# Gate rows of a mixture of experts spread through DRAM, with the transfers and GpSimd's steps placed by the same merge as the engines' steps

## The chip, the cores and the metric

One core of one Trainium2 chip runs the whole program. The metric is the device time of one execution in microseconds (us), lower is better. In the profile the engines are called PE (TensorE, matmuls), PEld (its weight loads), ACT (ScalarE), DVE (VectorE), POOL (GpSimd) and SP (SyncE, which here only issues transfers).

## The reference

A batch of 64 images of 224x224 goes through a stack. Only the last line of each mixture of experts concerns the change.

```python
tok = patches @ conv_w + conv_b                   # 196 patches per image, plus 2 class tokens = 198
for i in range(4):                                # tower: 8 heads of 16, MLP of 256
    h = h + attention(layernorm(h)); h = h + mlp(layernorm(h))
h = layernorm(h)
h = h + retention_softmax(layernorm(h))           # q k^T / sqrt(128) + decay mask
x = layernorm(h)                                  # mixture 0: 8 experts, hidden 512, top 2
h = h + layernorm(x + sum_e gate[token, e] * (gelu(x' W1[e] + b1[e]) @ W2[e] + b2[e]))
h = h + linear_attention(layernorm(h))            # q, k of unit length, decay, no softmax
x = layernorm(h)                                  # mixture 1: 8 experts, hidden 256, top 2
h = h + sum_e gate[token, e] * (relu(x W1[e] + b1[e]) @ W2[e] + b2[e])
```

`gate[token, e]` is zero but for the token's two best experts. The kernel computes all eight experts for every token and weighs them.

## The kernel before

Data stands transposed: 128 partitions are the features, and the free dimension holds the 396 tokens of two images. Such a pair is a unit of work. Two units, A and B (the `groups`), are in flight at once, each with its own four PSUM banks (`psA`, `psB`) and SBUF tiles (`hA`, `zA`, `workA`, ...). A loop of two iterations holds eight rounds each, and in one round each group takes one pair through the whole stack: 2 x 8 x 2 pairs of images are 64 images.

The order is written by a planner at build time. `stream()` lists the steps of one group for eight rounds, each with its engine and the steps that it follows. `TIMES` gives each step a latency, a time on its engine, and a bonus (`favour`). `merged()` goes through two copies of this list, one for A and one for B, and at each point takes the step that can start first, with ties within a margin broken by the longest path ahead plus the bonus. Its result `ORDER` is the program: each engine's block walks it and emits its own steps in that order, with waits on semaphores. An engine cannot pass over a step that waits.

A mixture (`moe_ops`) works like this. `gate` makes the logits (99 tokens on the partitions, 8 experts free), `top` and `gates` on DVE make the two weights, and `gates` ends by splitting them into three bf16 parts in the tile `cc`. `gateT` turns `cc` into `psum`, and ACT's `ct_read` copies that into `ct` (bf16, 128 partitions, of which rows e, 32+e and 64+e hold the parts of expert e). For each of 8 experts `e`:

- `up` (L973) multiplies by W1 into PSUM bank 0 or 1, ACT's `hid_tanh` or `hid_relu` (L1121) reads it into one of four `hid` buffers, and `down` (L996) multiplies by W2 into bank 2 or 3. Each expert has four such steps in mixture 0 and two in mixture 1.
- `spread` (L980) multiplies `ct` by a constant tile `expertb` that has ones in the rows of expert e. The result is the gate row of that expert in all 128 partitions. It takes a turn in banks 0 and 1, and ACT's `spread_read` (L1132) copies it into `cb`, one of two buffers (`G.q`).
- DVE's `term` (L1302) computes `(down + b2) * cb`, and `acc` (L1307) adds it up. `down` of expert e waits for `term` of expert e-2.

Images are loaded by SP: after the linear attention of a round has written `h` (L1336) for the last time, the 12 transfers of the next pair (`load_images`, L533) go out. `spread_columns` (L542, two copies on POOL) reorders the pixels for the next round's `conv`. In the kernel before SP and POOL are not placed by the planner: each takes its position from a step of PE:

```python
elif op == "gate" and n == 1:                       # POOL
    spread_columns(pool, G, XWAIT * (rnd + 1), NB * rnd)
...
if op == "gate" and n == 1:                         # SP
    sp.wait_ge(groups[g].s["h"], counts["h"])
    load_images(sp, groups[g], ...)
```

POOL also zeroes the padding of `keys` after `conv` (L1354), for which ACT's `k_read` (L1055) of the first layer waits, and does `k_fix` (L1361) in each layer's `qkv`, which DVE's `k_low` (L1186) needs. The maxima of the scores are eight `max` steps (L1194) on DVE.

Of the kernel before, what the change touches and what calls it, by code (L numbers as in the profile page):

```python
# [16 lines left out]
ALU = mybir.AluOpType  # L17
# [7 lines left out]
TT = TOK // 2  # L25
NB = 2
# [14 lines left out]
LH = 4  # L41
TW = 3 * TT
# [15 lines left out]
def constants():  # L58
# [9 lines left out]

    k = np.arange(D)
    c["expert"] = np.stack([np.repeat(((k % 32 == e) & (k < 96))[:, None], D, 1) for e in range(E)], 1).astype(np.float32)  # L70
# [17 lines left out]
class Group:  # L88
# [10 lines left out]
    "attn": {"av": (0.879, 0.81, 2138.4), "exp": (0.493, 0.38, 1903.7), "o_sum": (0.372, 0.271, -2748.7),  # L99
        "o_read": (0.335, 0.215, -4423.5), "o_scale": (0.354, 0.272, -4785.2), "proj": (0.499, 0.428,  # L100
        -1074.3), "proj_add": (0.412, 0.33, -3259.2), "rsum": (0.769, 0.695, 8498.1), "st": (0.61,
        0.425, -8311.6)},
    "conv": {"conv": (2.817, 2.653, 4146.1), "conv_h": (0.362, 0.302, 842.1)},
    "linear": {"av": (0.88, 0.81, 2673.6), "decay": (1.044, 0.964, -9362.2), "floor": (0.57, 0.48, -6049.7),
        "k_scale": (0.57, 0.487, -6706.2), "norm": (0.828, 0.665, 7245.9), "o_read": (0.5, 0.4,
        -4468.9), "proj": (0.853, 0.689, -4170.4), "proj_add": (0.566, 0.506, -3067.8), "q_scale":
        (0.554, 0.477, -4944.2), "qk": (0.828, 0.665, -5874.9), "qk_square": (0.5, 0.38, -4278.9),
        "rnorm": (1.189, 1.097, 294.8), "st": (0.655, 0.456, 2330.8), "v": (1.036, 0.873, -7270.1),
        "v_read": (0.597, 0.497, 9696.1)},
    "ln_full": {"center": (0.828, 0.665, 316.8), "center_read": (0.891, 0.776, -8113.2), "rstd": (1.081, 0.993,  # L110
        6297.2), "scale": (0.566, 0.484, -3663.7), "stat": (0.828, 0.665, 15331.5)},
    "ln_h": {"rstd": (0.734, 0.664, -2158.2), "scale": (0.36, 0.271, -3039.9), "square": (0.36, 0.258,
        2316.9), "stat": (0.5, 0.43, 9999)},
    "ln_z": {"rstd": (1.081, 0.994, -3076.6), "scale": (0.556, 0.474, -3751.8), "square": (0.522, 0.423,
        6242), "stat": (0.828, 0.665, -5934.8)},
    "mlp": {"fc1": (0.498, 0.338, 1806.8), "fc2": (0.498, 0.335, -2741.9), "fc2_add": (0.423, 0.363,
        -8293.4), "gelu": (0.591, 0.475, 8775.8)},
    "moe": {"acc": (0.57, 0.478, 2257.3), "ct_read": (0.5, 0.38, -9653.9), "down": (0.828, 0.665, -15230.5),
        "gap_exp": (0.206, 0.112, 1701.7), "gate": (0.785, 0.641, -7341.8), "gateT": (0.34, 0.175,
        -3704.9), "gates": (2.548, 2.473, 7833.7), "hid_relu": (0.59, 0.472, -6126.6), "hid_tanh":  # L120
        (0.59, 0.473, -11414.7), "spread": (0.331, 0.167, 1941.6), "spread_read": (0.497, 0.38,
        -2517.4), "term": (0.628, 0.545, -901.5), "top": (1.349, 1.262, -1674.4), "up": (0.828, 0.665,
        -10355.5)},
    "moe0_out": {"affine": (0.705, 0.608, -575.2), "out_add": (0.571, 0.511, 2490.1), "rstd": (1.082, 1.112,
        6663.3), "scale": (0.566, 0.506, 1760.2), "square": (0.532, 0.439, 7022.5), "stat": (0.932,
        0.769, 3315.5), "sum_z": (0.551, 0.468, -6146.1)},
    "moe1_out": {"out_add": (0.57, 0.51, -5073.8), "out_read": (0.597, 0.497, -9899.1), "out_turn": (0.637,
        0.474, 6212.1)},
    "qkv": {"k_low": (0.627, 0.544, -7264.5), "k_read": (0.677, 0.563, -8043.9), "max": (0.968, 0.885,
        -8917.6), "max_parts": (0.569, 0.399, -10897.5), "max_rows": (0.519, 0.364, -5772.9), "q_mask":  # L130
        (0.665, 0.565, 641.3), "q_shift": (0.618, 0.537, -6879.7), "q_both": (0.629, 0.541, -6080.5),
        "qk": (0.828, 0.665, -7679.8), "smax": (0.423, 0.301, 4604.2), "k_fix": (0.675, 0.656, -2543.1),
        "v": (1.036, 0.966, 1713.7), "v_read": (0.627, 0.477, -2251.5)},
    "retention": {"av": (1.509, 1.347, -7307.4), "exp": (0.741, 0.631, -5486.5), "max": (0.559, 0.477, -3730.2),
        "max_parts": (0.379, 0.319, 2406.8), "o_scale": (1.174, 1.114, 4542.8), "probsum": (1.505,
        1.344, 1776.1), "q_read": (0.49, 0.38, 873.3), "q_round": (0.366, 0.306, -4944.5), "qk": (0.829,
        0.758, -8531.4), "rsum": (1.017, 0.913, -3309.7), "smax": (0.51, 0.349, -749.2), "st": (1.462,
        1.298, 101.8), "v": (1.036, 0.872, -2081.5), "v_read": (0.597, 0.497, 4788.5)},
    "tower_out": {"tower_out": (0.682, 0.622, 6866.4)},
}  # L140


def normalized_by_image(add, after):
# [20 lines left out]
def conv_ops(add, last, n):  # L164
    return [add("dve", "conv_h", b, add("pe", "conv", b, last)) for b in range(NB)]
# [95 lines left out]
def moe_ops(add, last, n):  # L261
# [8 lines left out]
    def bank_free():  # L270
        return ring[-2:-1]
# [1181 lines left out]
```

## Time and profile before

| | |
|---|---|
| three runs | 7073.02, 7079.87, 7093.62 us (median 7079.87) |
| profiled execution | 7082.89 us, of which the span from first to last instruction is 7081.2 us |
| mean granted clock of PE | 0.986 of full speed |
| PE busy | 6207.9 us, 88% |
| ACT busy | 4989.3 us, 70% |
| DVE busy | 3665.8 us, 52% |
| POOL busy | 549.2 us, 8% |
| queue of SP and loads (q1) | 91.13 MB, 10.3% of 16 DMA engines |

The profile is one execution. Busy shares are means over stages with different limits, and a matmul's end is modelled, so two matmuls in a row overlap in it: the distance of their starts is what one costs. A timeline row with "x2" merges two instructions. Each full fp32 matmul of 396 columns appears as two instructions.

### The profile page before, as it was taken

How to read it: one execution, taken by the hardware profiler on the slowest of the kernel's cores; microseconds unless marked ns; L12 is line 12 of the kernel's file. 1: busy time of each engine (PE TensorE's matmuls, PEld its weight loads, DVE VectorE, ACT ScalarE, POOL GpSimd, SP SyncE). 2: the span in 40 equal slices, each digit the busy share in tenths (PEclk: the TensorE clock that was granted, in tenths of full speed). 3: DMA queues.
4: the chain of work that ended last, by engine and by line, in shares of the span. 5: the costliest groups of instructions: out<-in, count | busy, mean ns of one | idle time of the engine just before them, and what ended most of it. 6: DMA issues, size and time to landing. Idle time of an engine off the chain costs nothing. (4 is left out here: it accounts for less than half of the span.)

```text
span 7081.2 us, 115480 instructions
## 1 busy us (share of the span) xinstructions
PE 6207.9 (88%) x41828; PEld 3953.1 (56%) x41828; DVE 3665.8 (52%) x8793; ACT 4989.3 (70%) x10490; POOL 549.2 (8%) x624
## 2 busy tenths in 40 slices
PE   3898898988989898898888989889889898988989
PEld 3555555555555555555555555555555555565554
DVE  2636546364563645546355463654636456364563
ACT  0776868677686776868758687685876768677686
POOL 1001000010100101001010010100101010010100
PEclk9999999999999999999989999999999999999999
DMA  4002020110202002020010200202011020100202
GB/s 95 1 6 24 1 29 1 14 17 1 29 1 28 2 1 30 1 28 3 9 22 1 28 3 4 27 1 29 1 14 17 1 29 1 23 8 1 30 1 29
DMA packets 115684, 105.10 MB, mean 15 GB/s; under 512 B 8004, under 2 KB 113616, under 8 KB 114480
## 3 DMA queue, kind: packets, MB, share of 16 engines
q1 hardware_dynamic: 102096, 91.13, 10.3%
q10 hardware_dynamic: 13024, 6.49, 0.4%
q8 instruction: 349, 5.72, 0.3%
q14 instruction: 215, 1.76, 0.1%
HBM read 91.10 MB, written 6.49 MB: 14 GB/s over the span
## 5 line engine op out<-in xcount | busy, mean ns | idle before, releaser
L1121 ACT ACTIVATE workB<-psB,vec 128x396 f32<-128x396 f32 x768 | 448.4, 590 | 322.0 <-PE psB L973 316.3
L1121 ACT ACTIVATE workA<-psA,vec 128x396 f32<-128x396 f32 x768 | 447.9, 591 | 315.0 <-PE psA L973 306.4
L996 PE MATMUL psA<-workA,w 128*128 128x396 f32 x1536 | 647.4, 507 | 0.0
L996 PE MATMUL psB<-workB,w 128*128 128x396 f32 x1536 | 638.1, 499 | 0.0
L1071 ACT ACTIVATE workB<-psB 99x396 f32<-99x396 f32 x1024 | 458.0, 505 | 76.5 <-PE psB L855 66.7
L1194 DVE TENSOR_REDUCE negmB<-psB 99x4 f32<-99x788 f32 x512 | 490.7, 970 | 34.4 <-PE psB L830 33.8
L1194 DVE TENSOR_REDUCE negmA<-psA 99x4 f32<-99x788 f32 x512 | 488.3, 970 | 4.4 <-PE psA L830 2.5
L1071 ACT ACTIVATE workA<-psA 99x396 f32<-99x396 f32 x1024 | 457.1, 503 | 42.8 <-PE psA L855 42.2
L973 PE MATMUL psA<-workA,w 128*128 128x396 f32 x1024 | 430.8, 504 | 31.2 <-ACT workA L1121 30.7
L973 PE MATMUL psB<-workB,w 128*128 128x396 f32 x1024 | 431.4, 505 | 26.5 <-ACT workB L1121 15.5
L996 PEld LDWEIGHTS psB<-workB,w 128*128 128x128 f32 x1536 | 286.8, 190 | 208.8 <-issue 16.3
L996 PEld LDWEIGHTS psA<-workA,w 128*128 128x128 f32 x1536 | 280.0, 190 | 194.8 <-issue 19.2
L855 PE MATMUL psA<-q_partsA,keysA 64*99 64x198 f32 x4096 | 309.8, 268 | 67.1 <-ACT workA L1071 63.4
L1302 DVE SCALAR_TENSOR_TENSOR workB<-psB,vec,qB 128x396 f32<-128x396 f32 x224 | 140.6, 628 | 421.0 <-PE psB L996 415.8
L855 PE MATMUL psB<-q_partsB,keysB 64*99 64x198 f32 x4096 | 314.4, 272 | 36.0 <-ACT workB L1071 31.6
L1020 ACT ACT_TABLE_LOAD x266 | 341.3, 1283 | 4.8
L855 PEld LDWEIGHTS psA<-q_partsA,keysA 64*99 64x99 f32 x4096 | 232.8, 163 | 176.9 <-issue 159.1
L1302 DVE SCALAR_TENSOR_TENSOR workA<-psA,vec,qA 128x396 f32<-128x396 f32 x224 | 140.6, 628 | 358.1 <-PE psA L996 358.1
L855 PEld LDWEIGHTS psB<-q_partsB,keysB 64*99 64x99 f32 x4096 | 234.3, 165 | 156.7 <-issue 133.2
L1029 ACT ACTIVATE workB<-hB 128x198 f32<-128x198 f32 x288 | 99.9, 365 | 292.0 <-DVE hB L1164 181.6
L830 PE MATMUL psA<-keysA,q_partsA 64*99 64x198 f32 x2048 | 221.6, 291 | 78.5 <-DVE negmA L1194 59.0
L542 POOL COPY spareB<-arenaB 96x1568 f32<-96x1568 f32 x17 | 49.3, 2902 | 3063.4 <-DMA arenaB<-in_x 3063.4
(377 smaller groups left out, 13429.1 us busy)
## 6 DMA issues: line engine op xcount, KB each, us to landing
arenaA<-in_x SPq DMA_DIRECT2D x204, 189.0 KB, 9.4
arenaB<-in_x SPq DMA_DIRECT2D x204, 189.0 KB, 10.1
w<-in_m_w SPq DMA_DIRECT2D x2, 2048.0 KB
out<-workB ACTq DMA_DIRECT2D x16, 198.0 KB
out<-workA ACTq DMA_DIRECT2D x16, 198.0 KB
w<-in_m_w SPq DMA_DIRECT2D x2, 1024.0 KB
wqk<-in_w_qk SPq DMA_DIRECT2D x1, 1024.0 KB
fc<-in_w_fc SPq DMA_DIRECT2D x2, 512.0 KB
```

What stands on the lines that cost most here:

```text
L542: pool.tensor_copy(G.x_cols[b], src.rearrange("p s j -> p j s")).then_inc(G.columns, 1)
L830: mm = pe.matmul(G.ps[0:TT, 2 * par + half, qt * TOK:(qt + 1) * TOK], G.q_parts[r, grp, b * TOK + qt * TT:b * TOK + (qt + 1) * TT], G.k_hi ...
L855: mm = pe.matmul(G.ps[0:TT, (2 * i + half) % 3, kt * TOK:(kt + 1) * TOK], keys[r, 2 * grp + par, keys_of], G.q_parts[r, 2 * part + grp, b ...
L973: pe.matmul(bank(G, r % 2), w1[n][:, i, :], src[:, :], start=True, stop=True)\
L996: pe.matmul(bank(G, 2 + e % 2), w2[n][:, i, :], G.hid[:, i % 4, :], start=(f == 0), stop=(f == ft - 1)).then_inc(S["down"], 1)
L1020: act.preload_act_table_set("natural_log_exp_and_others")
L1029: act.activation(G.sq[:, cols], (G.h if kind == "ln_h" else G.z)[:, cols], ACT.Square).then_inc(S["sq"], 1)
L1071: act.activation(G.ring[0:TT, i % RING, :], G.ps[0:TT, i % 3, 0:2 * TOK], ACT.Exp, scale=HD ** -0.5).then_inc(S["exp"], 1)
L1121: act.activation(G.hid[:, i % 4, :], bank(G, r % 2), ACT.Gelu_apprx_tanh if n == 0 else ACT.Relu, bias=v("m0_b1" if n == 0 else "m1_b1", i ...
L1194: dve.tensor_reduce(G.negm[:, h0:h0 + 3:2, b, :], src, X, ALU.max, negate=True).then_inc(S["max"], 1)
L1302: dve.scalar_tensor_tensor(out=G.acc if i == 0 else G.sq, in0=bank(G, 2 + i % 2), scalar=v("m0_b2" if n == 0 else "m1_b2", i), in1=G.cb[:, ...
```

## The change

- `spread`, `spread_read` and the constant `expertb` go. `up` and `hid` alone take turns in banks 0 and 1.
- `gates` stops at the fp32 weights, without the split into parts. `gateT` is a transpose of them, and `ct` has 8 partitions of fp32.
- SP writes `ct` to a DRAM tensor `gate_rows` (`rows_out`, 8 rows of 396), waits for it, and then reads one row for each expert into all 128 partitions (`cb_load`). There are four buffers (the two of `G.q` and two new ones), each with its own semaphore. The first four loads follow `rows_out`; load e+3 waits for `term` e-1.
- SP's transfers (`rows_out`, `cb_load`, and the images as six steps of two transfers, `x_load`) and POOL's steps (`zero`, `k_fix`, `columns`) are now steps in `stream()`, placed by `merged()`, which has an engine `sp` and new handover times for it.
- All numbers of `TIMES` and the planner's constants are new, so the order changes throughout.

```diff
@@ moe_ops
     gate = add("pe", "gate", 0, last)
+    if n == 1:
+        images = [add("sp", "x_load", k, last) for k in range(len(PIECES) // 2)]
+        for b in range(NB):
+            pixels[b:] = [add("pool", "columns", b, images[-1])]
@@
             if m == 1:
                 ct = add("act", "ct_read", 0, add("pe", "gateT", 0, parts))
-        c = add("pe", "spread", e, ct, *bank_free())
-        cb.append(add("act", "spread_read", e, c, *([term[e - 2]] if e >= 2 else [])))
-        ring.append(cb[-1])
+                ct = add("sp", "rows_out", 0, ct)
+                for k in range(SLOTS):
+                    cb.append(add("sp", "cb_load", k, ct))
+        if e + 1 >= 2 and e + SLOTS - 1 < E:
+            cb.append(add("sp", "cb_load", e + SLOTS - 1, term[e - 1]))
@@ TIMES (one line of it)
+        (0.591, 0.489, -6816.3), "rows_out": (3.9, 0.5, 6522.5), "cb_load": (4.4, 0.5, -1996.3),
@@ planner
-YIELD = 0.085
-AHEAD = -69
-LOAD_COUNTS = 0.145
+YIELD = 0.231
+AHEAD = -15
+LOAD_COUNTS = 0.227
@@ term (DVE)
-                            dve.wait_ge(S["up_read"], at["up_read"] + (i + 1) * (ft + 1))
+                            rows = f"cb_in{i % SLOTS}"
+                            dve.wait_ge(S[rows], at[rows] + 16 * (i // SLOTS + 1))
@@ SP
+                        if op == "rows_out":
+                            sp.wait_ge(S["gateT"], at["gateT"] + 1)
+                            sp.dma_start(gate_rows[g], G.ct[:, :]).then_inc(S["gate_rows"], 16)
+                        elif op == "cb_load":
+                            sp.wait_ge(S["gate_rows"], at["gate_rows"] + 16)
+                            if i >= SLOTS:
+                                sp.wait_ge(S["term"], at["term"] + i - SLOTS + 1)
+                            sp.dma_start(G.cb[i % SLOTS], gate_rows[g, i:i + 1, :].to_broadcast([D, NC]))\
+                                .then_inc(S[f"cb_in{i % SLOTS}"], 16)
+                        elif op == "x_load":
+                            sp.wait_ge(S["h"], at["h"])
+                            load_images(sp, G, (...) % (BATCH // NB), PIECES[2 * i:2 * i + 2])
```

Three places show how the order moves. The first is PE in the second round, where A is in linear attention (`qA`, `arenaA`, `wvb`, `ones`) and B in mixture 1 (`w_1`). Before:

```order
L804 MATMUL psA<-zA,wlin 128x396 x2
L813 MATMUL psA<-wvb,zA 99x128 x4
L932 MATMUL psA<-workA,ones 128x396
L996 MATMUL psB<-workB,w_1 128x396
L980 MATMUL psB<-ctB,expertb 128x396
L932 MATMUL psA<-workA,ones 128x396
L973 MATMUL psB<-zB,w_1 128x396
L996 MATMUL psB<-workB,w_1 128x396
L973 MATMUL psB<-zB,w_1 128x396
L996 MATMUL psB<-workB,w_1 128x396
L980 MATMUL psB<-ctB,expertb 128x396
L973 MATMUL psB<-zB,w_1 128x396
```

The same place of the changed kernel (`up` is L972 there, `down` L987):

```order
L972 MATMUL psB<-zB,w_1 128x396
L796 MATMUL psA<-workA,meanm 128x396
L804 MATMUL psA<-zA,wlin 128x396 x2
L813 MATMUL psA<-wvb,zA 99x128 x4
L932 MATMUL psA<-workA,ones 128x396 x2
L945 MATMUL psA<-qA,arenaA 99x198 x8
L987 MATMUL psB<-workB,w_1 128x396
L972 MATMUL psB<-zB,w_1 128x396
L987 MATMUL psB<-workB,w_1 128x396
L945 MATMUL psA<-qA,arenaA 99x198 x4
```

B's matmuls that stood between A's steps up to the first scores (L945) now stand behind them; the first of them (L987) is `down` 4, which waits for `term` 0 and so for the first gate row.

The second is DVE in the same round's end, where B begins the next round (`qkv` of layer 0) and A is in mixture 1. Before:

```order
L1164 TENSOR_TENSOR hB<-psB,posb 128x196 x2
L1172 TENSOR_TENSOR zB<-hB,psB 128x198 x2
L1302 SCALAR_TENSOR_TENSOR workA<-psA,vec,qA 128x396
L1307 TENSOR_TENSOR q_bfA<-q_bfA,workA 128x396
L1179 SCALAR_TENSOR_TENSOR q_partsB<-psB,vec,q_partsB 128x396 x2
L1186 SCALAR_TENSOR_TENSOR keysB<-psB,halves,workB 128x2x197 x4
L1194 TENSOR_REDUCE negmB<-psB 99x2x2
```

Now (`k_low` is L1170 there, `term` L1280, `acc` L1285, `max` L1178):

```order
L1148 TENSOR_TENSOR hB<-psB,posb 128x196 x2
L1156 TENSOR_TENSOR zB<-hB,psB 128x198 x2
L1163 SCALAR_TENSOR_TENSOR q_partsB<-psB,vec,q_partsB 128x396 x2
L1170 SCALAR_TENSOR_TENSOR keysB<-psB,halves,workB 128x2x197 x2
L1280 SCALAR_TENSOR_TENSOR q_bfA<-psA,vec,qA 128x396
L1280 SCALAR_TENSOR_TENSOR workA<-psA,vec,qA 128x396
L1285 TENSOR_TENSOR q_bfA<-q_bfA,workA 128x396
L1170 SCALAR_TENSOR_TENSOR keysB<-psB,halves,workB 128x2x197 x2
L1280 SCALAR_TENSOR_TENSOR workA<-psA,vec,gate_rowsA 128x396
L1285 TENSOR_TENSOR q_bfA<-q_bfA,workA 128x396
L1178 TENSOR_REDUCE negmB<-psB 99x2x2 x3
```

A's first three `term` steps and two `acc` steps now stand among B's `k_low` steps, ahead of B's first maximum.

The third is SP, of the changed kernel, in the first round (of the images, the last two transfers of B's twelve and the first of A's):

```order
L541 DMA arenaB<-in_x 16x14x216
L541 ISA
L541 DMA arenaB<-in_x 16x14x216
L1364 DMA gate_rows<-ctB 8x396 [waits gateT_B]
L1370 DMA qB<-gate_rows 128x396 [waits gate_rows_B] x2
L1370 DMA gate_rowsB<-gate_rows 128x396 [waits gate_rows_B] x2
L1370 DMA qB<-gate_rows 128x396 [waits term_B,gate_rows_B] x2
L1370 DMA gate_rowsB<-gate_rows 128x396 [waits term_B,gate_rows_B] x2
L541 ISA [waits h_A]
L541 DMA arenaA<-in_x 16x14x216
```

In mixture 1 the gate rows of a group are issued behind the twelve image transfers of that group. On POOL the order of a round becomes columns of B, `zero` and `k_fix` of B, columns of A, `zero` and `k_fix` of A; before, the columns of both stood ahead of the rest. The number of activation table loads in the program goes from 266 to 290, of which 24 are extra ones in the loop body.

## Rows read from the trace of the kernel before

**Rows 1.** The page: each engine's busy share of 40 slices, PE's granted clock, the DMA share

```profile
PE   3898898988989898898888989889889898988989
ACT  0776868677686776868758687685876768677686
PEclk9999999999999999999989999999999999999999
DMA  4002020110202002020010200202011020100202
```

**Rows 2.** Busy time in four stretches, core 0 (busy us, count)

```profile
1060.00:1260.00 200.00, 170.38 (x1602) 118.53 (x1601) 129.68 (x282) 163.69 (x384) 18.68 (x28) 0.98 0.00 1
1300.00:1340.00 40.00, 39.40 (x125) 22.18 (x124) 9.95 (x29) 23.88 (x41) 0.00 (x0) 1.00 0.00 1
1392.00:1400.00 8.00, 5.29 (x24) 2.90 (x25) 5.87 (x32) 4.92 (x10) 0.00 (x0) 1.00 1.15 123
1434.00:1472.00 38.00, 36.09 (x174) 22.14 (x172) 25.48 (x42) 18.93 (x37) 8.51 (x7) 1.00 0.34 37
```

**Rows 3.** PE's timeline around one spread in mixture 0 (start, duration)

```profile
874.35 0.83 PE L996 MATMUL psB<-workB,w 128*128 128x396 f32 x2
875.01 0.33 PE L980 MATMUL psB<-ctB,expertb 128*128 128x396 bf16 x1
875.18 0.83 PE L973 MATMUL psB<-workB,w 128*128 128x396 f32 x2
```

**Rows 4.** Groups by line: the spread and its read

```profile
L980 PE MATMUL psA<-ctA,expertb 128*128 128x396 bf16 x256 | 85.5, 334 | 11.6 <-ACT ctA L1126 9.5 <-ACT workA L1121 2.1
L1132 ACT ACTIVATE qA<-psA 128x396 f32<-128x396 f32 x256 | 128.1, 500 | 116.1 <-PE psA L980 114.2
```

**Rows 5.** A's chain from mixture 0 to the linear output, on PE and DVE

```profile
955.59 1.49 PE L996 MATMUL psA<-workA,w 128*128 128x396 f32 x4
979.48 0.44 PE L945 MATMUL psA<-qA,arenaA 32*99 32x198 f32 x4
990.73 0.57 DVE L1336 TENSOR_TENSOR hA<-hA,psA 128x396 f32<-128x396 f32 x1 [2.83 <-PE psA L961]
```

**Rows 6.** SP's timeline: image transfers of two rounds

```profile
952.78 6.23 SPq L533 DMA_DIRECT2D arenaB<-in_x  x12
991.48 6.32 SPq L533 DMA_DIRECT2D arenaA<-in_x  x12
1386.63 5.95 SPq L533 DMA_DIRECT2D arenaB<-in_x  x12
```

**Rows 7.** POOL's wait for B's images, and the image transfers' landings

```profile
975.83 2.93 POOL L542 COPY spareB<-arenaB 96x1568 f32<-96x1568 f32 x1 [192.05 <-DMA arenaB<-in_x]
DMA to landing us min/median/max: 3.6/9.6/17.3
```

**Rows 8.** Table loads, and PE's waits behind them in mixture 0

```profile
L1020 ACT ACT_TABLE_LOAD x266 | 341.3, 1283 | 4.8
872.67 0.93 PE L973 MATMUL psB<-workB,w 128*128 128x396 f32 x2 [0.60 <-ACT workB L1121]
1357.71 1.49 PE L973 MATMUL psA<-workA,w 128*128 128x396 f32 x2 [1.96 <-ACT workA L1121]
```

**Rows 9.** POOL, ACT, DVE and PE where B begins a round

```profile
1439.51 2.82 PE L787 MATMUL psB<-spareB,cw 96*128 96x196 f32 x16
1448.65 2.87 POOL L542 COPY arenaA<-arenaA 96x1568 f32<-96x1568 f32 x1
1449.19 2.75 DVE L1307 TENSOR_TENSOR q_bfA<-q_bfA,workA 128x396 f32<-128x396 f32 x1
1451.74 2.39 ACT L1055 ACTIVATE keysB<-psB,qk_alt,halves 128x394 fp32r<-128x394 f32 x4 [1.03 <-POOL keysB L1354]
1453.30 2.60 DVE L1186 SCALAR_TENSOR_TENSOR keysB<-psB,halves,workB 128x394 fp32r<-128x394 f32 x4 [0.28 <-POOL workB L1361]
```

**Rows 10.** The end of the program, on PE

```profile
7038.33 0.92 PE L800 MATMUL psA<-hA,center 128*128 128x396 f32 x2
7071.76 1.49 PE L996 MATMUL psA<-workA,w 128*128 128x396 f32 x4
```

**Rows 11.** The set-up's load of the constant, and a stretch of the set-up

```profile
arenaB<-in_c_expert SPq DMA_DIRECT2D x1, 512.0 KB
24.00:44.00 20.00, 0.00 (x0) 0.00 (x0) 0.00 (x0) 0.00 (x0) 0.00 (x0) 1.00 1.07 235
```

More of the change, by code:

```diff
@@ L41 @@
 LH = 4
+PIECES = [(b, half, c) for b in range(NB) for half in range(2) for c in range(CH)]
+SLOTS = 4
 TW = 3 * TT
@@ L98 @@
 TIMES = {
[L99 to L133, printed above, removed]
@@ new lines @@
+    "mlp": {"fc1": (0.5, 0.403, -2904.9), "fc2": (0.5, 0.338, -861.5), "fc2_add": (0.42, 0.339, -8946.1),
+        "gelu": (0.584, 0.489, 9433.1)},
+    "moe": {"acc": (0.571, 0.482, 5846.3), "ct_read": (0.501, 0.381, -6138.1), "down": (0.828, 0.665,
+        -16533.5), "gap_exp": (0.206, 0.112, 10371.2), "gate": (0.865, 0.72, -206.4), "gateT": (0.342,
+        0.179, -3738.3), "gates": (1.9, 1.85, 5966.6), "hid_relu": (0.591, 0.473, -2364.3), "hid_tanh":
+        (0.591, 0.489, -6816.3), "rows_out": (3.9, 0.5, 6522.5), "cb_load": (4.4, 0.5, -1996.3),
+        "x_load": (12.5, 2.52, -847.9), "columns": (2.86, 2.8, 487.2), "term": (0.629, 0.538, -3798.9),
+        "top": (1.352, 1.266, -3359.2), "up": (0.829, 0.665, -7045.8)},
@@ new lines @@
+    "moe0_out": {"affine": (0.706, 0.608, 6259.1), "out_add": (0.572, 0.512, 6240.4), "rstd": (1.082, 1.112,
+        7209.6), "scale": (0.566, 0.506, 1362.1), "square": (0.532, 0.439, 13739.6), "stat": (0.933,
+        0.769, -741.8), "sum_z": (0.552, 0.468, 597.4)},
+    "moe1_out": {"out_add": (0.57, 0.51, -4494.8), "out_read": (0.597, 0.497, -6425.6), "out_turn": (0.642,
+        0.478, 5319.6)},
+    "qkv": {"k_low": (0.627, 0.552, -10520.3), "k_read": (0.678, 0.564, -12505.2), "max": (0.969, 0.886,
+        -6473.8), "max_parts": (0.57, 0.401, -8716.4), "max_rows": (0.527, 0.364, -3554.7), "q_mask":
+        (0.671, 0.566, 2004.7), "q_shift": (0.62, 0.537, -7329), "q_both": (0.629, 0.547, -301), "qk":
+        (0.829, 0.665, -6304.9), "smax": (0.427, 0.355, 3603.7), "k_fix": (0.679, 0.659, -7583.9), "v":
+        (1.037, 0.966, -1749.1), "v_read": (0.627, 0.477, -5845)},
@@ L161, in centered, with conv_ops @@
     return normalized(add, after, square=False)
-def conv_ops(add, last, n):
-    return [add("dve", "conv_h", b, add("pe", "conv", b, last)) for b in range(NB)]
+def conv_ops(add, last, pixels):
+    conv = [add("pe", "conv", b, last, *pixels[b:b + 1]) for b in range(NB)]
+    add("pool", "zero", 0, conv[-1])
+    return [add("dve", "conv_h", b, conv[b]) for b in range(NB)]
 def qkv_ops(add, last, n):
@@ L267, in moe_ops @@
     parts = add("dve", "gates", 0, eg)
-    ring, hid, down, term = [], [], [], []
-    def bank_free():
-        return ring[-2:-1]
+    hid, down, term = [], [], []
     def fill_down(m):
@@ L346, in stream @@
     for rnd in range(ROUNDS):
-        step("conv", 0, rnd, lambda add: conv_ops(add, last, 0))
+        step("conv", 0, rnd, lambda add: conv_ops(add, last, pixels))
         for l in range(DEPTH):
@@ L359, in stream @@
         step("ln_z", 0, rnd, lambda add: normalized(add, last))
-        step("moe", 0, rnd, lambda add: moe_ops(add, last, 0))
+        step("moe", 0, rnd, lambda add: moe_ops(add, last, 0, pixels))
         step("moe0_out", 0, rnd, lambda add: add(
@@ L496, in tower_kernel @@
             G.q = sb(f"q{t}", [D, 2, NC])
-            G.cb = G.q
+            more = sb(f"gate_rows{t}", [D, SLOTS - 2, NC])
+            G.cb = [G.q[:, 0], G.q[:, 1], *(more[:, k] for k in range(SLOTS - 2))]
             G.o = G.q
@@ L736, in _ @@
                 for G in groups:
-                    spread_columns(pool, G, XWAIT, 0)
+                    pool.wait_ge(G.x_in, XWAIT)
+                    for b in range(NB):
+                        wait(pool, G.columns, b)
+                        spread_columns(pool, G, b)
         with nc.Block() as block:
@@ L744, in _ @@
                     pool.sem_clear(G.columns)
-        def wait(eng, sem_, count):
-            if count > 0:
-                eng.wait_ge(sem_, count)
         def real(ap):
```

153 lines of the change are left out of this document (76 added, 77 removed).

## The prediction

> **What bounds the kernel now.** I began with the page's slices [rows 1]. PE is busy for eight or nine tenths everywhere, at nearly full clock; ACT swings between six and eight tenths, and the DMA engines are idle but for short bursts. A mean of 88% does not say where PE is the limit, so I took four stretches [rows 2]. In the attention layers (1060 to 1260) PE has 170.4 of 200 us and ACT 163.7: neither is full, and the two groups wait for each other. In mixture 0 (1300 to 1340) PE has 39.4 of 40 us and ACT only 23.9: here PE is the limit. At the gate of B's mixture 1 (1392 to 1400) PE has 5.3 of 8 us. Where B starts its next round while A is in mixture 1 (1434 to 1472) PE has 36.1 of 38 us. Then the timelines. One spread starts at 875.01 and the next matmul at 875.18, so where PE is full a spread costs 0.17 us, not the 0.33 of its row [rows 3]. Last the transfers: B's images are issued from 952.78 [rows 6] and POOL can use them at 975.83 [rows 7], 23.05 us later.
>
> **The change part by part**
>
> *Spreads.* Each group has 8 experts x 2 mixtures x 16 rounds: 256 spreads of each group [rows 4], 512 in all, 512 x 0.17 = 87 us of PE. The 256 of mixture 0 lie where PE is full: 256 x 0.17 = -43 us. Of the 256 of mixture 1 I count half, -22 us: A's share lies beside B's `qkv`, B's beside A's linear chain, and both are partly latency. The bounds for these are 0 and -44.
>
> *Spread reads.* 512 x 0.5 us of ACT go [rows 4]. ACT is not the limit in any mixture stretch [rows 2], so they count nothing; PE, which is full, hides them. The matmul that replaces a spread is none, and the shorter `gates` matters only at the gate of mixture 1.
>
> *A's chain.* While A goes from the last `down` of mixture 0 (from 955.59) to its first linear scores (979.48) and to `h` (990.73) [rows 5], B fills PE. In the new order B's matmuls of that place stand behind A's scores. By my count of the order, PE has 12.5 us of work in the piece up to the scores where it had 17.8, so PE will idle more there. But A no longer waits behind B's matmuls, in a piece of 22 to 24 us. What idles is paid back if the chain gets shorter. I take -1 us a round, -16 us; the bounds are 0 and -3 a round.
>
> *Table loads.* 24 more in the loop body, 48 executed, of 1.283 us each [rows 8]. They come in pairs (to the logarithm's table and back to tanh). PE's waits behind such pairs were 0.60 and 1.96 us [rows 8]. 24 pairs x about 1 us = +24 us; bounds 14 and 47.
>
> *The gate row's new way.* In mixture 0 the row has no images ahead of it. `term` 0 stands some 11 us of PE work behind `gateT`, and two transfers take at least twice the shortest landing, 2 x 3.6 = 7.2 us [rows 7]: hidden. In mixture 1 SP issues `rows_out` behind twelve image transfers. If the row waits for all of them, the first gate row is there at 23.05 + 7.2 = 30.3 us after `h`. B needs it for `down` 4. By the new order PE reaches A's scores first, and those come 10.7 + 22.4 = 33 us after B's `h` (10.7 us: 16 full matmuls of 0.665 up to A's last `down`; 22.4: the chain of [rows 5]). So B is covered by 3 us. A needs it where `term` 0 stands, after B's second `k_low`. B's `conv` comes 15 us after A's `h` and some 1.5 us later in the new order; `k_low` starts 13.8 us after `conv` [rows 9], of which 2 go (below) and the second step adds 1: about 30 us. So A is just covered. Zero cost, but each further us of delay is paid in A's half, 16 us for each.
>
> At this place a rule speaks against the change. The Trainium skill, "DMA: Bandwidth & Descriptors", section "Queues, rings and completion order", has each DMA engine consume the descriptors of a queue in ring order, so a small write issued behind the images waits for them. By it the row's write can't overtake; the 30.3 us above is the sum with it, and without it the row would come at about 12 + 7 = 19 us and cost nothing in either group. That hangs on the order of the queue, which no row here shows.
>
> *POOL's copies.* Before, the copies of A's columns stood ahead of B's `zero`. ACT's `k_read` waited 1.03 us for it, and A's `acc`, 0.57 us long elsewhere, took 2.75 beside a copy of 2.87 us, with B's `q_both` behind it [rows 9]. Now the copies follow B's `k_fix`, and run beside A's `acc` 1 and 2, which stand among B's `k_low` steps and ahead of its maxima. I see 2.2 us given back at one place and up to 2 x 2.2 taken at the other, against A's mixture being done earlier. I take 0; bounds -2 and +3 us a round.
>
> The same is a rule of the Trainium skill ("SBUF — State Buffer", section "SBUF: two separate sides"): VectorE's operations with two SBUF inputs and GpSimd's hold a shared port in turns, each for its whole instruction. By the row an `acc` loses 2.2 us; by the rule up to 2.9, a whole copy. The trace agrees in kind.
>
> *Ends.* In the last round of each of the two loop iterations nothing of B is left to fill A's mixture 1. At the program's end A's `h` is ready at 7038.0, the first gate row would be there at 7068.3, and behind `term` 0 (0.6) come 12 `down` and 9 `up`, 14.0 us, so the last matmul ends at 7082.9 instead of 7073.1 [rows 10]. That is +10 us twice, +20. The set-up drops 512 KB at 235 GB/s, -2 us [rows 11].
>
> *Sum,* against the profiled execution of 7082.9 us: -43 -22 -16 +24 +0 +20 -2 = -39, 7044 us. That execution was 3 us above the median of the runs, so the forecast for the median is 7041 us.
>
> **Attention.** A third of the round's time is layers of attention whose order is nearly unchanged: two pairs of neighbours swap in each half layer. I count nothing for it.
>
> **The rivals**
>
> - *PE is the whole limit.* Every spread counts (-87) and the mixtures keep their idle share: 7083 - 87 - 16 + 24 = 7008, with the ends covered; about 7005. For it: PE at nine tenths everywhere. Against: 1392 to 1400, where PE waits for a chain [rows 2].
> - *The saving goes into waiting.* A's linear chain and B's `qkv` (with `acc` behind POOL's copies) set the round, and PE only idles more: -43 + 24 + 20 + 2 x 16 (POOL's place) - 22 = +11 at worst, -15 without POOL's: 7065 to 7090, about 7076.
> - *The gate row comes too late: slower.* The mechanism is `term` 0 on DVE in mixture 1, waiting behind the images, with B's `k_low` and maxima queued behind it. It decides from 30 us after `h` for A and 33 for B. With landings of 6 us instead of 3.6 the row comes at 35 us: +5 for A and +2 for B, 7 x 16 = +112, about 7150. With the median landing of 9.6 [rows 7] it comes at 42 us and the loss would be double and more. For it: every transfer of a burst lands late (median 9.6). Against: the median is that of images that queue, and gate rows queue behind at most three others.
>
> **How the numbers follow.** My forecast (7015 to 7060) has 0.43, PE alone 0.13, the saving lost 0.24, the late row 0.20. This kernel's runs differ by 0.3%, 21 us, and this is what can be told from no change. Faster than 7059: 0.55; within: 0.22; slower than 7101: 0.23. The range is 6990 to 7130: it leaves out half of the late row's cases and the far end of PE alone.
>
> **What the profile after would show.** No L980; PE's share in mixture 0 unchanged, with starts of 0.665 us unbroken. `term` 0 of mixture 1 would show its wait: short or none (right), or several us on a DMA with DVE idle (late row). POOL's copies would start behind B's `k_fix`, with an `acc` of 2 to 3 us. The time from B's images of one round to the next, 433.9 us here [rows 6], should fall by 2 to 4 us. I am wrong if that falls by 6, or rises.

## The result, and the profile after

| | before | after |
|---|---|---|
| median of the runs | 7084.91 us (20 runs, 7071.52 to 7100.96) | 7051.43 us (20 runs, 7040.82 to 7081.53) |
| ratio, 95% interval | | 0.9957 [0.9948, 0.9967] |
| the profiled execution's span | 7081.2 us | 7052.4 us |
| TensorE's mean granted clock | 0.986 | 0.982 |
| PE's matmuls | 41,828 | 41,316 |
| ACT's table loads | 531 | 579 |

The changed kernel is faster by 0.43%, 33 us, where 7041 was forecast. The page's slices after, to be read against [rows 1]: PE looks the same at this coarseness, and the DMA engines carry the gate rows now.

```profile
PE   3898898989889898898978989889898888989888
ACT  0776858667586775858748577685866758677585
PEclk9999999999999999999989999999999999999999
DMA  4011030210303003030110301203021030300303
```

The four stretches of [rows 2], each shifted to where the same work now stands (busy us and count of PE, PEld, DVE, ACT, POOL, then PE's clock, DMA share, GB/s):

```profile
1049.00:1249.00 200.00, 170.84 (x1641) 118.53 (x1638) 129.49 (x287) 165.42 (x389) 17.57 (x27) 0.99 0.01 1
1288.00:1328.00 40.00, 39.82 (x123) 22.60 (x122) 8.49 (x26) 20.18 (x35) 0.00 (x0) 1.00 0.16 40
1368.00:1376.00 8.00, 7.27 (x30) 4.22 (x30) 4.67 (x27) 5.83 (x11) 0.00 (x0) 1.00 1.17 111
1417.00:1455.00 38.00, 33.55 (x145) 20.42 (x143) 24.13 (x36) 14.87 (x28) 8.62 (x7) 1.00 0.46 78
```

Mixture 0 is as full as before (39.82 of 40). At the gate of B's mixture 1 PE works 7.27 of 8 us, where it had 5.29: B reaches its gate earlier, while A still has `down` matmuls of mixture 0 to fill it. Where B begins its round beside A's mixture 1, PE has fallen from 36.09 to 33.55 of 38 us.

The slices can't tell where 29 us of span went. For that I cut every round of each group at PE's first matmul of three operations: `conv`, the gate of mixture 0, and the gate of mixture 1. The times are means over the rounds, in us. The first and the ninth round, which start an iteration of the loop, are left out of the first stage, and the stage that leads across the loop's turn is left out of the third.

| stage | A before | A after | B before | B after |
|---|---|---|---|---|
| `conv` to gate of mixture 0 (attention) | 247.8 | 250.6 | 261.0 | 260.7 |
| gate to gate (mixture 0, linear) | 132.4 | 126.6 | 121.1 | 112.8 |
| gate of mixture 1 to next `conv` | 49.7 | 50.8 | 48.3 | 54.3 |
| round | 429.9 | 428.0 | 430.4 | 427.8 |

By A's columns a round gained 5.8 us in mixture 0 and the linear layer and gave back 1.1 us in mixture 1 and 2.8 us in attention. By B's it gained 8.3 us, gave back 6.0 us in mixture 1, and attention cost nothing. The net is 1.9 or 2.6 us a round. The two groups share the engines, so a stage that one of them loses may only have moved, and neither column alone says what a part of the kernel cost. Cut at the marks of both groups, a round is this (means over the twelve rounds that are not at an end of a loop iteration):

| from | to | before | after |
|---|---|---|---|
| `conv` of B | `conv` of A | 39.9 | 40.4 |
| `conv` of A | B's gate of mixture 0 | 221.2 | 220.3 |
| B's gate of mixture 0 | A's gate of mixture 0 | 27.3 | 30.2 |
| A's gate of mixture 0 | B's gate of mixture 1 | 93.9 | 82.7 |
| B's gate of mixture 1 | A's gate of mixture 1 | 38.5 | 43.9 |
| A's gate of mixture 1 | next `conv` of B | 9.8 | 10.4 |
| round | | 430.6 | 427.8 |

Where both groups are in attention the round gained 0.8 us. From B's first mixture gate to its second it gained 8.3, and from there to A's `conv` it gave back 6.4.

SP's timeline after shows the gate row's new way (start, duration, what it moves; compare [rows 6]), then the landings of the row loads and who waited for them:

```profile
934.62 6.35 SPq L541 DMA_DIRECT2D arenaB<-in_x  x12
948.07 0.29 SPq L1364 DMA_DIRECT2D gate_rows<-ctB  x1
956.02 0.82 SPq L1370 DMA_DIRECT2D qB<-gate_rows  x2
1000.67 0.82 SPq L1370 DMA_DIRECT2D qA<-gate_rows  x2
```
```profile
  DVE q_bfA L1280: 19.9, 2
DMA to landing us min/median/max: 2.9/3.4/6.4
```

The write is issued 13.4 us after the images and has landed when the first load starts, 21.4 us after them. In mixture 0, where no images are under way, B's first row load starts 1.4 us behind the write:

```profile
834.77 0.29 SPq L1364 DMA_DIRECT2D gate_rows<-ctB  x1
836.18 0.79 SPq L1370 DMA_DIRECT2D qB<-gate_rows  x2
```

Over all rounds, the time from the write's issue to the first load is 1.4 to 3.6 us there (mean 2.4), and 6.9 to 10.7 us behind images (mean 9.1). With a landing of 3.4 us the first gate row of mixture 1 is there 24.8 us after the images. I had put it at 30.3. B's `term` 0 stands at 965.34, 5.9 us later than the row; A's at 1009.14, 5.1 us later. Over the ordinary rounds the row is 4.4 to 8.1 us early, and nobody waits: the 19.9 us are two waits, both A's, one at the end of each iteration of the loop.

A's chain after (compare [rows 5]), on PE and DVE:

```profile
944.41 2.16 PE L987 MATMUL psA<-workA,w 128*128 128x396 f32 x6
965.57 0.75 PE L945 MATMUL psA<-qA,arenaA 32*99 32x198 f32 x10 [2.58 <-DVE arenaA L1301]
979.34 0.57 DVE L1314 TENSOR_TENSOR hA<-hA,psA 128x396 f32<-128x396 f32 x1 [1.69 <-PE psA L961]
```

Counted from the last four `down` matmuls (945.08 here), the chain to the first scores went from 23.9 to 20.5 us and from there to `h` from 11.3 to 13.8 us in this round. Over all 16 rounds the means went from 24.9 to 20.6 us and from 10.1 to 14.1 us.

The same place in the next round, in windows of 4 us, shows what the second part pays for:

```profile
1388.00:1392.00 4.00, 0.91 (x3) 0.30 (x2) 2.09 (x4) 2.82 (x5) 1.64 (x1) 1.00 0.14 50
1392.00:1396.00 4.00, 3.76 (x21) 2.34 (x22) 3.65 (x8) 0.05 (x1) 0.00 (x0) 0.70 0.35 86
1396.00:1400.00 4.00, 4.00 (x29) 1.64 (x29) 2.16 (x4) 1.13 (x2) 0.00 (x0) 0.88 0.22 56
```

PE works 0.91 of 4 us while A's chain stands between its norms and its scores, and right behind that the granted clock falls to 0.5, the lower of its two levels (1.2 of 2.4 GHz), which makes 0.70 and 0.88 in these windows: 1.7 us of full clock are lost. Counted over the whole span in windows of 2 us, such falls cost 101 us of full clock in 33 places before and 129 us in 47 places after. About half of either sum lies at the ends and starts of the two loop iterations; in an ordinary round it is 4.3 us before and 5.1 us after.

### The profile page after: what moved, and what is told of

Its sections match the earlier page's. It is cut to its first block and busy times, and to the rows that moved or that the text cites. A ratio compares the mean times of both kernels' runs of the same rounds, so it can differ in the third digit from the quotient of the medians.

```text
span 7052.4 us, 113694 instructions
## 1 busy us (share of the span) xinstructions
PE 6150.1 (87%) x41316; PEld 3928.9 (56%) x41316; DVE 3618.0 (51%) x8536; ACT 4819.6 (68%) x10026; POOL 543.2 (8%) x622
## 5 line engine op out<-in xcount | busy, mean ns | idle before, releaser
L987 PE MATMUL psA<-workA,w 128*128 128x396 f32 x1536 | 643.7, 506 | 14.5 <-DVE q_bfA L1280 13.3
L987 PE MATMUL psB<-workB,w 128*128 128x396 f32 x1536 | 655.6, 514 | 0.0
L1178 DVE TENSOR_REDUCE negmA<-psA 99x4 f32<-99x788 f32 x512 | 489.1, 970 | 11.4 <-PE psA L830 11.4
L1178 DVE TENSOR_REDUCE negmB<-psB 99x4 f32<-99x788 f32 x512 | 484.2, 969 | 10.7 <-PE psB L830 10.7
L972 PE MATMUL psA<-workA,w 128*128 128x396 f32 x1024 | 431.4, 506 | 15.3 <-ACT workA L1111 15.3
L972 PE MATMUL psB<-workB,w 128*128 128x396 f32 x1024 | 426.7, 501 | 18.7 <-ACT workB L1111 18.7
L987 PEld LDWEIGHTS psB<-workB,w 128*128 128x128 f32 x1536 | 289.7, 194 | 212.6 <-issue 16.0
L987 PEld LDWEIGHTS psA<-workA,w 128*128 128x128 f32 x1536 | 282.0, 190 | 209.6 <-issue 19.4
L855 PE MATMUL psB<-q_partsB,keysB 64*99 64x198 f32 x4096 | 315.1, 272 | 50.7 <-ACT workB L1062 42.8
L830 PE MATMUL psB<-keysB,q_partsB 64*99 64x198 f32 x2048 | 217.1, 286 | 122.0 <-DVE negmB L1178 55.6
L972 PEld LDWEIGHTS psB<-workB,w 128*128 128x128 f32 x1024 | 189.2, 190 | 166.9 <-ACT workB L1111 40.8
L796 PE MATMUL psB<-workB,meanm 128*128 128x198 f32 (+1 forms) x768 | 245.1, 415 | 40.8 <-ACT workB L1020 36.5
```

What stands on the lines that cost most here:

```text
L796: pe.matmul(o, meanm[:, :], G.sq[:, cols], start=True, stop=True)\
L830: mm = pe.matmul(G.ps[0:TT, 2 * par + half, qt * TOK:(qt + 1) * TOK], G.q_parts[r, grp, b * TOK + qt * TT:b * TOK + (qt + 1) * TT], G.k_hi ...
L855: mm = pe.matmul(G.ps[0:TT, (2 * i + half) % 3, kt * TOK:(kt + 1) * TOK], keys[r, 2 * grp + par, keys_of], G.q_parts[r, 2 * part + grp, b ...
L972: pe.matmul(bank(G, i % 2), w1[n][:, i, :], src[:, :], start=True, stop=True)\
L987: pe.matmul(bank(G, 2 + e % 2), w2[n][:, i, :], G.hid[:, i % 4, :], start=(f == 0), stop=(f == ft - 1)).then_inc(S["down"], 1)
L1178: dve.tensor_reduce(G.negm[:, h0:h0 + 3:2, b, :], src, X, ALU.max, negate=True).then_inc(S["max"], 1)
```

## The experiments

Each is a change to the kernel after, except where it says otherwise. All medians and ratios are against runs of the kernel before made beside them.

**1. The new way, the old interleave**

```
-    ORDER = merged(OPS)
+    ORDER = regrouped(merged(OPS))   # per engine, which group stands next: as in the kernel before
```

> The changed kernel's way of spreading the gate rows, with the operations of the two groups interleaved on PE, ACT, DVE, POOL and SP as in the kernel before (spreads and their reads taken out, row transfers put where the gate row and the terms stand). Theory 1 (the removed spreads are the gain, and the new order costs: attention went from a mean of 247.8 to 250.6 us a round): the attention layers take 243.5 to 249 us again, B's gate to gate in the mixtures falls from 123.1 to about 119, and the time is 7085 - 65 = about 7020, less than the changed kernel's 7051. Theory 2 (the new order is the gain; saved spreads alone go into waiting): about 7085, and B's gate to gate stays at 121 to 123.

Measured: 7289.61 us, 1.0279 [1.0261, 1.0296]. Neither theory: 206 us slower than before. DVE's waits in this kernel (us in total, times, longest):

```profile
DVE q_bfB L1302 <- DMA qB<-gate_rows: 188.7, 16, 12.9
DVE q_bfA L1302 <- DMA qA<-gate_rows: 182.5, 16, 12.3
```

This is the prediction's third rival, the late row. In the old interleave `term` 0 stands some 12 us ahead of the row, once in each group and round, and the time rose by 12.9 us a round. In the changed kernel `term` 0 stands behind the row and does not wait. No run takes these waits away and leaves all else, so that they are the whole of the rise is a reading.

**2 and 3. The spreads' matmuls put back, mixture by mixture**

```
+                            if n == 0 and i % ft == 0:      # the other kernel: n == 1
+                                pe.matmul(bank(G, i % 2), identb[0:TT, :], mask_kq[:, :, :], start=True, stop=True)
```

> The changed kernel with one more bf16 matmul of 396 columns ahead of each expert's first up of mixture 0 (256 in all), overwritten by it: the spreads' PE time without their waits, in the changed order. If PE is the whole limit in mixture 0, +256 x 0.17 = +43 us (7095), gate to gate +1.4 us in both groups at each of two places. If the stage has slack, under +15 us.

> The same in mixture 1 (256 matmuls). The prediction counted half: +22 us (7073). Rival: PE now idles there beside A's linear chain and beside B's first attention layer, so 0 to +8; and if the matmuls fill idle time in which the clock now drops, it could even be faster than 7051.

Measured: 7082.29 us, 0.9998 [0.9987, 1.0009], and 7079.96 us, 0.9992 [0.9982, 1.0002]. The 256 matmuls of mixture 0 cost 31 us (0.12 each, not 0.17) and those of mixture 1 cost 29 (0.11). In the first, B's gate to gate went from 112.8 to 114.7 us and A's from 126.6 to 128.1. No full stage and no half stage: both mixtures pay about the same.

**4 and 7. The reads on ACT put back too**

```
 # 4: ahead of each expert's first hid, which waits for it
+                                act.activation(G.hid[:, i % 4, :], bank(G, i % 2), ACT.Copy).then_inc(S["extra"], 1)
+                                act.wait_ge(S["extra"], at["extra"] + i // ft + 1)
 # 7: behind each expert's last hid, where nothing waits for it
+                                act.activation(G.spare[64:D, :].rearrange("p (a b) -> p a b", a=4), w1[0][64:D, 0:4, 0:NC // 4], ACT.Copy).then_inc(S["extra"], 1)
```

> Both, and a read of 128x396 by ACT for each (0.5 us, 512 in all), ahead of the expert's first hid. If the ACT reads are hidden behind a full PE, this is the sum of the two before. If ACT is part of the limit in the mixtures, 10 us or more above that sum.

> The changed kernel with the extra matmuls of both mixtures and an extra ACT read for each expert behind the expert's last hid, where nothing waits for it (that run with the read ahead of the hid took 7179, 69 us over the sum of the matmuls). If a read off the chain is hidden by a full PE: 7051 + 31 + 28 = 7110. If ACT's time itself is part of the limit: near 7179.

Measured: 7179.03 us, 1.0126 [1.0108, 1.0145], and 7148.66 us, 1.0091 [1.0078, 1.0104]. A read took 0.50 us in run 4 and 0.53 us in run 7, where it reads SBUF instead of PSUM. The reads cost 68 us over the sum of the two matmul runs when a `hid` waits for them, and 38 us when nothing does. That a third of ACT's time is free did not make them free.

**5 and 6. The gate rows ahead of the images**, in the new interleave and in the old

```
 if op == "x_load":
-    load_images(sp, G, ..., PIECES[2 * i:2 * i + 2])
+    continue
 if op == "cb_load":
     sp.dma_start(G.cb[i % SLOTS], ...)
+    if n == 1 and i == SLOTS - 1:
+        load_images(sp, G, ...)
```

> The changed kernel, but in mixture 1 SP issues all twelve image transfers behind the first four row loads instead of ahead of the row's write. In the steady rounds the first gate row now lands 24.8 us after the image issue, 5 to 6 us before its term: hidden, so nothing is won there. At the ends of the two loop iterations term 0 of A waits 19.9 us in all; that wait should be gone, and the time falls by up to 13 us (PE's own wait there), 7038 to 7045. If the images then come late for the next conv or the iteration's end, or the copies meet another stage, it is slower than 7051.

> The interleave of the kernel before with rows through DRAM, where terms waited 371 us for their first row (7290 us), now with the row loads ahead of the images. Theory 1 (the late row is the whole of that loss, and the removed spreads are worth about 60 us, the sum of what the extra matmuls of both mixtures cost): the waits on the rows are gone and the time is 7085 - 60 = about 7025, below the changed kernel. Theory 2 (the old interleave without the spreads stalls by itself): 7060 to 7100. Theory 3 (images late instead): above 7150.

Measured: 7051.98 us, 0.9956 [0.9942, 0.9969], which is no difference to the changed kernel, and 7280.19 us, 1.0280 [1.0266, 1.0293]. In the first the wait at the ends moved: A's `term` 4 waits 13.0 us for the fifth row, which now stands behind the images. In the second the waits for a first row fell from 371 to 90 us in all, and another wait took their place. POOL's timeline, and ACT's wait for it:

```profile
1029.43 2.79 POOL L570 COPY spareA<-arenaA 96x1568 f32<-96x1568 f32 x1 [31.04 <-DMA arenaA<-in_x]
1035.08 0.12 POOL L1356 MEMSET keysB<- 128x16 f32 x1
```
```profile
ACT keysB L1068 <- POOL keysB L1356: 233.6, 14, 19.4
```

POOL has A's copies ahead of B's `zero` in the old order. The images now come late, POOL waits for them, and B's `k_read` waits for POOL's `zero` (1.03 us in [rows 9], up to 19.4 here).

**9. The same with POOL's operations in the new order**

```
 PICKS = {
-    "pool": ...   # as in the kernel before: the copies ahead of zero
+    "pool": ...   # as in the changed kernel: behind k_fix
```

> PE, ACT and DVE in the interleave of the kernel before, rows through DRAM ahead of the images, and POOL's operations in the changed kernel's order (the copies behind k_fix, not ahead of the other group's zero, where they blocked ACT's k_read for 233.6 us in all in the run before this one). Theory 1 (what cost that run was only POOL's place beside late images): the wait is gone and the time is 7085 - 60 = 7025, below the changed kernel's 7051; gate to gate of A 129 to 130, A's gate to conv back at 50. Theory 2 (the old interleave cannot live without its spreads, and the new order is what pays): 7060 to 7100.

Measured: 7047.05 us, 0.9944 [0.9929, 0.9959]. One engine's order, at 8% busy, moved the time by 233 us. With it the old interleave of PE, ACT and DVE is as fast as the new one, though its `term` steps still wait 154 us in all for rows. Its rounds differ in kind: attention 246.0 us in A (250.6 in the changed kernel), gate to gate 128.8 (126.6), gate to `conv` 52.0 (50.8). It has no table loads more than before.

**8. The row's write from another queue**

```
+                            act.wait_ge(S["gateT"], at["gateT"] + 1)
+                            act.dma_start(gate_rows[g], G.ct[:, :]).then_inc(S["gate_rows"], 16)
```

> The changed kernel with the row's write issued from ACT's queue behind ct_read; the loads stay on SP. If the write waits for the images only because it stands in their queue, it lands in 1 to 3 us, as in mixture 0 (1.4), and the first load is issued 5 to 6 us earlier but lands behind the images, about 2 us earlier than now. If the images fill the DMA engines whatever the queue, the write still takes about 8 us. Time: the ends gain 0 to 4 us, ACT pays 32 issues: 7045 to 7060.

Measured: 7060.96 us, 0.9961 [0.9947, 0.9975]. The write left the images' queue: 1,024 packets moved from the hardware queue q1 to q10. The timelines of SP and ACT:

```profile
937.53 6.09 SPq L541 DMA_DIRECT2D arenaB<-in_x  x12
959.26 0.82 SPq L1371 DMA_DIRECT2D qB<-gate_rows  x2
```
```profile
950.99 0.27 ACTq L1118 DMA_DIRECT2D gate_rows<-ctB  x1
```

It still took 8.3 us (950.99 to 959.26), against 8.0 in the images' own queue. Over all rounds the mean behind images is 8.8 us (9.1 in the images' own queue), and 2.3 us in mixture 0, where no images are under way. In both kernels it lands about 2 us after the images' end: the DMA share falls at about 954 in the changed kernel and at 957.5 here.

```profile
956.00:957.00 1.00, 1.00 (x4) 0.34 (x3) 0.47 (x1) 0.59 (x1) 0.00 (x0) 1.00 1.19 130
957.00:958.00 1.00, 1.00 (x4) 0.34 (x2) 0.00 (x0) 0.51 (x2) 0.00 (x0) 1.00 0.44 43
958.00:959.00 1.00, 0.68 (x3) 0.30 (x2) 0.00 (x0) 0.86 (x2) 0.00 (x0) 1.00 0.06 9
```

It waits for the images, but not because it stands in their queue.

**10. Matmuls that nobody reads, where PE waits in A's linear chain**

```
+                            if kind == "linear" and g == 0 and i == 0:          # qk 0: 7; st 0: 9, behind floor 1
+                                for _ in range(7):
+                                    pe.matmul(bank(G, 3), identb[0:TT, :], mask_kq[:, :, :], start=True, stop=True)
```

> The changed kernel with 7 and 9 bf16 matmuls of 396 columns, whose results nobody reads, put where PE waits in A's linear chain (ahead of its first projection and of its first scores; 1.77 and 2.58 us of waiting in a round, 1.1 and 1.5 us of matmuls). The granted clock falls to 0.5 for 3.4 us right behind this place in each round. If the idle time ahead of it is what lowers it, and that costs time: the dip there is gone and the round is 1 to 2 us shorter, 7020 to 7040. If the clock's fall there costs nothing because the chain is the limit: 7051. If the fill delays the chain: up to +1 us a round, 7067.

Measured: 7015.79 us, 0.9897 [0.9882, 0.9913]: 16 matmuls more a round, 256 in all, and 36 us less. PE's timeline at the place, and the windows there (compare those of the kernel after):

```profile
1390.88 1.68 PE L942 MATMUL psA<-mask_kq,identb 99*128 99x396 bf16 x9 [0.67 <-DVE arenaA L1301]
1392.80 1.08 PE L952 MATMUL psA<-qA,arenaA 32*99 32x198 f32 x16 [0.23 <-DVE arenaA L1308]
```
```profile
1389.00:1393.00 4.00, 2.79 (x15) 1.33 (x17) 2.13 (x5) 2.47 (x5) 0.00 (x0) 1.00 0.00 0
1393.00:1397.00 4.00, 4.00 (x31) 2.35 (x30) 3.93 (x9) 0.59 (x1) 0.00 (x0) 1.00 0.29 103
1397.00:1401.00 4.00, 4.00 (x31) 1.94 (x32) 1.34 (x3) 1.18 (x2) 0.00 (x0) 1.00 0.31 51
```

The clock stays at its upper level here in every round. A's gate to gate fell from 126.6 to 124.5 us, and B's gate to `conv` from 54.3 to 52.2. Falls in the span: 35 places, 103 us, against 47 and 129. A's first scores come no later in the chain (20.5 us in the mean, 20.6 without the fill): PE's wait ahead of them shrank by what the fill took. From the scores to `h` the mean fell from 14.1 to 12.1 us. The kernel after shows the same price: its A goes from gate to gate in 126.1 us in rounds with one fall there (1.7 us of full clock) and in 127.2 to 127.7 with two, and here in 124.5 with none. The span of the profiled execution is 28 us shorter, and 26 us less of full clock are lost. That the fall of the clock is what costs the time is shown here as far as one edit can: beside the matmuls it adds only a wait for `floor` ahead of the nine, on which the scores' own inputs depend too.

**12. The same at three more places**

```
+                            if kind == "ln_full" and n == g:     # ahead of the centering's wait: 6
+                            if g == 1 and n == 0 and i == 0:     # ahead of B's first scores: 7
```

> The kernel of the fill in A's linear chain (7015.8 us), with the same kind of unread matmuls at three more places where PE waits ahead of a fall of the clock that its profile still shows: 6 ahead of the centering of A behind its last attention layer and of B behind its retention (waits of 1.50 and 1.32 us a round), 7 ahead of B's first scores of a round (1.59 us). Of about 30 falls in its rounds some 20 lie behind these places. If idle PE time is what lowers the clock there as well and each fall costs 1.7 us: -20 to -35 us, 6980 to 6996. If other chains are the limit there, so that PE at half clock still keeps up: 7010 to 7020. If the fill delays what it stands ahead of: slower than 7020.

Measured: 7023.82 us, 0.9919 [0.9906, 0.9933]. The falls went down again (27 places, 92 us), and the time did not: the interval against before overlaps that of run 10, and its centre is higher. Whether PE at half clock kept up at these places or the fill took as much as it gave, the run does not tell.

**11. POOL's copies held back**

```
+                            if g == 0 and i == 0:
+                                pool.wait_ge(S["acc"], at["acc"] + 2)
```

> The changed kernel with POOL's copies of A's columns held until A's acc 2 is done, so that acc 1 and 2 (2.78 and 1.51 us beside the copies) take 0.57 each, 3.1 us of DVE a round ahead of B's maxima. If that stretch of DVE is on the path: -1 to -3 us a round, 7003 to 7035. If B's chain waits for something else there: 7051 within 10. If the copies only meet other steps of DVE later: the same or slower.

Measured: 7061.04 us, 0.9958 [0.9942, 0.9974], no difference. DVE's timeline:

```profile
1009.60 0.57 DVE L1285 TENSOR_TENSOR q_bfA<-q_bfA,workA 128x396 f32<-128x396 f32 x1
1013.40 3.17 DVE L1285 TENSOR_TENSOR q_bfA<-q_bfA,workA 128x396 f32<-128x396 f32 x1
```

`acc` 1 and 2 take 0.57 us again, and `acc` 3 takes 3.17 beside the copies instead. The collision moved by one expert.

## Why the prediction held, and where it did not

**Mixtures.** I had spreads of mixture 0 at -43, of mixture 1 at -22, A's chain at -16 and table loads at +24: -57 us, -3.6 a round. Measured by the stages it is -5.8 + 1.1 = -4.7 a round in A and -8.3 + 6.0 = -2.3 in B. The 6 us that B's mixture 1 gives back I had not seen at all; by the marks of both groups the stretch from B's gate of mixture 1 to A's `conv` grew by 6.4 us, where I had counted a gain. No run prices the table loads by themselves. The size of a spread was off in both mixtures. Runs 2 and 3 price 256 of them at 31 and 29 us, so -60 for the two where I had -65, but not one full and one half.

**ACT's reads.** This step failed. I counted them at nothing, since "ACT is not the limit in any mixture stretch". Put back off the chain, they cost 38 us. ACT is free for a share of the time, but a read ahead of a `hid` in ACT's order delays that `hid`, and PE has only two banks' worth of slack. The 38 us are measured; the last sentence is my reading of them. All of it put back into the new order (7148.66) is 64 us above the kernel before, so by this run the new order would have been a loss with the spreads.

**A's chain.** In the mean of 16 rounds 4.3 us were won to the scores, more than the bound of 3, and 4.1 were given back from the scores to `h`. The sum is -0.2 a round, where -1 was counted; in the one round of [rows 5] it is -0.9. I had not seen the second part, and run 10 shows a cause of half of it: PE idles ahead of the scores, the clock falls, and the work behind them runs at half clock. Without the fall 12.1 us are left, against 10.1 before.

**Attention.** "I count nothing for it", since its order was nearly unchanged. A's stage grew by 2.8 us a round and B's did not grow. A's extra time is not where both groups are in attention (221.2 to 220.3 us) but behind it, where B is already in mixture 0 (27.3 to 30.2). By layers of A, the two middle ones take 50.9 us in most rounds of both kernels; the first went from 49.0 to 51.8 up to 51.8 to 53.4, and the last from 55.7 to 60.7 up to 59.2 to 60.0. Falls of the clock do not explain it: A's rounds without any fall in this stage took 243.5 us before and 248.7 in run 10, and in the kernel after the stage lost less full clock than before (2.8 against 3.7 us in an ordinary round). Run 9, with the old interleave and no more table loads than before, has 246.0. How much of the shift is the interleave and how much the 48 more table loads, and how much of it costs the round anything, no run separates. The stage is also more than the third of a round that I gave it: 248 of 430 us.

**The gate row.** Hidden in the steady rounds, as said, and with more room: 24.8 us after the images, not 30.3, and 4.4 to 8.1 us to spare, not 0 to 3. The estimate took two landings of 3.6 us behind the images' end as POOL saw it (23.05); the write in fact lands 21.4 us after the issue. Run 8 puts the write in another queue, and it waits as long: 8.3 us against 8.0. So the order of the queue, on which I had let this hang, is not what holds it: here a small write lands about 2 us after the end of the burst, in either queue. I had drawn on the Trainium skill, "DMA: Bandwidth & Descriptors", section "Queues, rings and completion order", for the order in a ring alone. The same section of the Trainium skill has each engine alternate between the rings it has work for, a packet at a time, and has a completion signalled only after every earlier write of that DMA engine, across its queues. By the first the write need not wait for the whole burst, by the second it may be told of late all the same. The trace has the late landing; which of the two sets its 8.3 us, no run here shows.

**The late row as a rival.** Its mechanism is real, and its price was too high: I had put 16 us for each us of delay in each group. In run 1 the waits of both groups add up to 371 us, and the time is 206 us above the kernel before and 238 above the changed one, some 9 to 10 us for each us of delay in a group. Whether the row is late depends on the place of `term` 0, which the order sets.

**POOL's copies.** Zero was counted, and run 11 saw no difference. Over all 224 `acc` of each group, the time above 0.57 us rose from 41 us (19 in A, 22 in B) to 46 us (all in A). The Trainium skill, "SBUF — State Buffer", section "SBUF: two separate sides", has the two engines take turns for whole instructions. The trace agrees: 2.78 and 3.17 us for an `acc` beside copies of 2.84 to 2.86 (the changed kernel and run 11). What I had not seen is what POOL's order does when its data is late (runs 6 and 9).

**Ends.** +20 was counted, +10 came: the stretch across the loop's turn grew by 2.9 us while an ordinary round of A shrank by 1.9, and the tail from A's last images to the end grew from 42.8 to 48.0. The row was 5.5 us earlier than I had it. Against [rows 10], the tail on DVE and PE:

```profile
7027.85 0.63 DVE L1280 SCALAR_TENSOR_TENSOR q_bfA<-psA,vec,qA 128x396 f32<-128x396 f32 x1 [9.93 <-DMA qA<-gate_rows]
7046.67 0.68 PE L992 MATMUL psA<-ident,hA 128*99 128x128 f32 x4 [1.97 <-DVE hA L1317]
```

**Set-up.** -2 was counted: A's first image transfers of the program start 1.4 us earlier.

**The sign that I had named.** B's images of the two rounds I had quoted came 426.7 us apart instead of 433.9, a fall of 7.2, where I had said that 6 or more would prove me wrong. The round that I had picked was a poor yardstick: it lost 6.8 us to falls of the clock. The 14 ordinary intervals went from a mean of 430.0 to 427.9 us, a fall of 2.1, inside my 2 to 4.

**Sums of the rivals.** Two were added up wrong: for PE alone 7083 - 87 - 16 + 24 is 7004, not 7008, and the saving lost without POOL's place is -21, not -15. Neither moves the forecast.

**What was luck.** Removed spreads are worth 60 us in the new order and their reads 38, together 98. The gain is 33, so everything else, the new order with its falls of the clock, the table loads and the ends, took 65 back. The sum had +26 for that (-16 + 24 + 20 - 2) and nothing for the reads. The reads that I left out (-38) and what I put too low (39) nearly cancel. That the forecast is only 10 us off is owed to this, and not to each step. In the old interleave, with rows and POOL arranged for it, the same removal is worth 38 us (run 9).

## What to carry to other kernels

A saving on one engine moves the idle time, and idle time on PE has a price of its own: look for falls of the granted clock behind each new gap, and try whether a few unread matmuls in a gap of the chain pay (-36 us here, the fastest version of this study), but test each gap, since three more gaps filled in the same way gave nothing. When data takes a slower path, the order must put its first use late enough, and every in-order engine that touches late data must have nothing urgent behind it: POOL, 8% busy, was worth 233 us. A single round is no yardstick when rounds differ by 7 us; cut all of them into stages first, and with two groups in flight cut at the marks of both.

## What the runs showed of the hardware that I had not expected

- A small write of 12.4 KB to DRAM took 8.3 us from ACT's queue while twelve image transfers of SP's queue were under way, and 8.0 us from SP's queue; with no images under way it took 1.4 to 3.6 us.
- The granted clock fell behind a stretch in which PE's longest single wait was 2.58 us, with waits of 1.77 and 0.75 us ahead of it. With 16 matmuls in that stretch, some 2.7 us of work (their starts are 0.167 us apart), it did not fall.
